# A gated linear attention layer and its feed-forward layer on eight cores: first two tiles by weight block, gated output in two buffers, two transposes by DMA

## The edit

The first two tiles are computed together, one weight block at a time. SG becomes two buffers. In tiles 1 to 14 the decayed keys are transposed by DMA from KD to KS, and in the second phase y by DMA from YB to YT; the copies of ScalarE go with them. The order of the chunk output, the gate logits and the V units inside a tile changes too, and in the second phase each product has a fixed pair of PSUM buffers. The conversions of the second phase's weights to bf16 move from tiles 2, 3, 4 to tiles 3, 6, 9.

```diff
-            SG = sb("SG", 4096, BF16)
+            SG = [sb("SG0", 4096, BF16), sb("SG1", 4096, BF16)]
...
-            YT = [sb2("YT0", 8 * 258, BF16), sb2("YT1", 8 * 258, BF16)]
+            YT = [sb2("YT0", 8 * 272, BF16), sb2("YT1", 8 * 272, BF16)]
...
+            def block_major(ps, w, xt, blk):
+                for tb in range(2):
+                    for kc in range(8):
+                        mm = E.matmul(ps[:, tb * 512:(tb + 1) * 512],
+                                      xt[:, kc * 256 + tb * 128:kc * 256 + tb * 128 + 128],
+                                      w[:, blk * 4096 + kc * 512:blk * 4096 + kc * 512 + 512],
+                                      start=(kc == 0), stop=(kc == 7))
+                return mm
...
             def state(j, s, h):
                 ps = py(j, f"st{h}")
-                E.wait_ge(s_ktc, 2 * s + h // 2 + 1)
+                if s == 0:
+                    E.wait_ge(s_ktc, h // 2 + 1)
+                else:
+                    E.wait_ge(s_kst[h // 2], 16 * s)
...
+            E.wait_ge(s_xt[0], 16)
+            E.wait_ge(s_wv[0], 16)
+            v_block(0, 0)
+            E.wait_ge(s_xt[1], 16)
+            v_block(1, 0)
+            E.wait_ge(s_gw, 32)
+            E.wait_ge(s_init, 2)
+            low_rank(0)
+            E.wait_ge(s_wv[1], 16)
+            v_block(0, 1)
+            E.wait_ge(s_z1b, 1)
+            gate_logits(py(0, "Z0"), 0)
+            gate_logits(py(0, "Z1"), 1)
+            v_block(1, 1)
...
+            k_unit(0, 1)
+            E.wait_ge(s_ez, 1)
+            scores(0, 0, 0)
...
+            E.wait_ge(s_wg[1], 16)
+            E.wait_ge(s_sg, 1)
+            g_block(0, 1)
+            state(1, 0, 0)
+            E.wait_ge(s_sg, 2)
+            g_block(1, 1)
+            state(1, 0, 1)
...
+            k_unit(1, 1)
+            E.wait_ge(s_su, 6)
+            chunk_out(1, 0, 0)
+            E.wait_ge(s_wg[2], 16)
+            E.wait_ge(s_ke, 3)
+            g_block(0, 2)
+            E.wait_ge(s_su, 8)
+            chunk_out(1, 0, 1)
+            E.wait_ge(s_ke, 4)
+            g_block(1, 2)
+            E.wait_ge(s_wg[3], 16)
+            E.wait_ge(s_sg, 5)
+            g_block(0, 3)
+            E.wait_ge(s_og, 2)
+            chunk_out(1, 0, 2)
+            E.wait_ge(s_sg, 6)
+            g_block(1, 3)
+            E.wait_ge(s_og, 4)
+            chunk_out(1, 0, 3)
...
                 scores(j, s, 1)
+                chunk_out(j, s, 0)
                 E.wait_ge(s_vd, 2 * j + 1)
-                gate_logits(1)
-                chunk_out(j, s, 0)
+                gate_logits(PX[0], 1)
                 E.wait_ge(s_ez, 2 * j + 1)
-                v_unit(j, 1, False)
+                v_unit(j, 1)
                 E.wait_ge(s_pm, 2 * s + 2)
                 chunk_out(j, s, 1)
+                E.wait_ge(s_ez, 2 * j + 2)
+                v_unit(j, 2)
                 E.wait_ge(s_og, 8 * s + 2)
-                key_transposes(j, s, 0)
-                E.wait_ge(s_ez, 2 * j + 2)
-                v_unit(j, 2, False)
+                chunk_out(j, s, 2)
+                E.wait_ge(s_va, 2 * j + 1)
+                v_unit(j, 3)
                 E.wait_ge(s_og, 8 * s + 4)
-                chunk_out(j, s, 2)
-                E.wait_ge(s_ktc, 2 * s + 1)
-                key_transposes(j, s, 1)
-                E.wait_ge(s_va, 2 * j + 1)
-                v_unit(j, 3, False)
-                E.wait_ge(s_og, 8 * s + 6)
                 chunk_out(j, s, 3)
...
-            E.wait_ge(s_og, 8 * s + 6)
-            out_proj(1, 0, PR[2])
-            E.wait_ge(s_og, 8 * s + 8)
-            y_transposes(0, 0, PR[3])
-            E.wait_ge(s_u, 1)
-            y_transposes(0, 1, PR[0])
-            E.wait_ge(s_u, 2)
-            out_proj(1, 1, PR[1])
+            for tb in range(2):
+                E.wait_ge(s_og, 8 * s + (6 if YSLOT[(NT, "o2")] == tb else 8))
+                out_proj(1, tb, PR[2 + tb])
...
+            def gate_block(t, b):
+                E.wait_ge(s_gp, 2 * b + t + 1)
+                E.activation(SG[t][:, :].rearrange("p (a c) -> p a c", a=2)[:, :, b * 512:(b + 1) * 512],
+                             PX[t][:, :].rearrange("p (a c) -> p a c", a=2), AF.Silu).then_inc(s_sg, 1)
...
+            decay_k(1)
+            norm(1, 0, 0)
+            gate_block(0, 2)
+            norm(1, 0, 1)
+            gate_block(1, 2)
+            gate_block(0, 3)
+            norm(1, 0, 2)
+            gate_block(1, 3)
+            norm(1, 0, 3)
             for j in range(2, NT):
                 s = j - 1
                 low_rank_copy(j)
-                logits_exp(j, 0)
-                logits_exp(j, 1)
+                logits_exp(j, PX[1], 0)
                 norm(j, s, 0)
+                logits_exp(j, PX[0], 1)
...
+            load_xt(0)
+            load_v(0)
+            load_xt(1)
             E.dma_start(out=gw1[:, :], in_=gw1_d[:, :]).then_inc(s_gw, 16)
-            load_xt(0)
             E.dma_start(out=gw2[:, :], in_=gw2_d[:, :]).then_inc(s_gw, 16)
-            for b in range(4):
-                E.dma_start(out=WV[:, b * 4096:(b + 1) * 4096], in_=wv_d[b, :, :]).then_inc(s_wv[b], 16)
-                if b == 1:
-                    load_xt(1)
+            load_v(1)
+            load_v(2)
+            load_v(3)
...
                 if 0 < j < NT - 1:
-                    E.wait_ge(s_kp, 2 * j)
-                    E.wait_ge(s_gp, 4 * j)
+                    if j == 1:
+                        E.wait_ge(s_gp, 7)
+                    else:
+                        E.wait_ge(s_kp, 2 * j)
+                        E.wait_ge(s_gp, 4 * j)
                     load_xt(j + 1)
...
+                if 0 < j < NT - 1:
+                    E.wait_ge(s_st, 4 * j)
+                    for hp in range(2):
+                        E.wait_ge(s_kd, 2 * j + hp + 1)
+                        E.dma_start_transpose(out=KS[:, hp * 1024:(hp + 1) * 1024].rearrange("p (k t) -> p k t", k=8),
+                                              in_=KD[:, hp * 1024:(hp + 1) * 1024]).then_inc(s_kst[hp], 16)
...
+            def transpose_y(i):
+                wait(E, s_xk, i - 1)
+                wait(E, s_cy, i)
+                for tb in range(2):
+                    E.wait_ge(s_yb, 2 * i + tb + 1)
+                    E.dma_start_transpose(out=YT[i % 2][:, :].rearrange("p (k t) -> p k t", k=8)[:, :, 16 + tb * 128:144 + tb * 128],
+                                          in_=YB[:, tb * 1024:(tb + 1) * 1024]).then_inc(s_yt[i % 2], 16)
+
+            for i in range(NT):
+                if i + 2 < NT:
+                    load_o(i + 2)
+                    load_x(i + 2)
+                transpose_y(i)
```

More of the change, by code:

```diff
@@ L173, in tensor_program, with tok_major @@
         def tensor_program(E):
-            def tok_major(ps, w, sw, xt, tb, half, first):
+            def tok_major(ps, w, xt, tb, half):
                 for ng in range(2):
                     blk = half * 2 + ng
-                    if first:
-                        E.wait_ge(sw[blk], 16)
                     for kc in range(8):
                         mm = E.matmul(ps[:, ng * 512:(ng + 1) * 512],
+                                      xt[:, kc * 256 + tb * 128:kc * 256 + tb * 128 + 128],
[6 more added lines that the diff above has]
+                        mm = E.matmul(ps[:, tb * 512:(tb + 1) * 512],
                                       xt[:, kc * 256 + tb * 128:kc * 256 + tb * 128 + 128],
@@ L232, in chunk_out, with key_transposes @@
                 mm.then_inc(s_o, 1)
[L234 to L238, removed]
+            def key_transposes(hp):
+                ps = py(1, f"kt{hp}")
+                E.wait_ge(s_kd, hp + 1)
+                for c4 in range(4):
+                    for sk in range(2):
                         c = (hp * 4 + c4) * 256 + sk * 128
-                        mm = E.matmul(ps[:, sk * 512 + c4 * 128:sk * 512 + (c4 + 1) * 128],
-                                      KD[:, c:c + 128], ident[:, :], start=True, stop=True)
+                        mm = E.matmul(ps[:, c4 * 256 + sk * 128:c4 * 256 + sk * 128 + 128], KD[:, c:c + 128],
+                                      ident[:, :], start=True, stop=True)
                 mm.then_inc(s_kt, 1)
@@ L262, in low_rank, with gate_logits, v_unit, q_unit @@
                 mm.then_inc(s_z1, 1)
-            def gate_logits(half):
+            def gate_logits(ps, half):
                 for m4 in range(4):
                     m = half * 4 + m4
-                    mm = E.matmul(PX[1 - half][:, m4 * 256:(m4 + 1) * 256], gw2[:, m * 128:(m + 1) * 128],
+                    mm = E.matmul(ps[:, m4 * 256:(m4 + 1) * 256], gw2[:, m * 128:(m + 1) * 128],
                                   z1b[:, :], start=True, stop=True)
                 mm.then_inc(s_z, 1)
-            def v_unit(j, n, first):
-                return tok_major(PX[n % 2], WV, s_wv, XT[j % 2], n % 2, n // 2, first).then_inc(s_vp, 1)
+            def v_unit(j, n):
```

(176 more changed lines are left out.)

179 lines of the change are left out of this document (85 added, 94 removed).

## What the kernel has to compute

```python
q = heads(x @ Wq, DK) * scale
k = heads(x @ Wk, DK)
v = heads(x @ Wv, DV)
gk = heads(jax.nn.log_sigmoid(x @ gk_w1 @ gk_w2 + gk_b2) / GATE_NORM, DK)
# scan over time, per head:
#   S = S * exp(g_t)[..., None] + k_t[..., None] * v_t[..., None, :];  o_t = q_t @ S
g = (x @ Wg).reshape(B, L, N_HEADS, DV)
rms = o * jax.lax.rsqrt(jnp.mean(o * o, axis=-1, keepdims=True) + EPS)
o = rms * g_norm_w * (g * jax.nn.sigmoid(g))
y = layernorm(x + o.reshape(B, L, VALUE_DIM) @ Wo)

y_prev = jnp.concatenate([zeros, y[:, :-1, :]], axis=1)
xr = mu_r * y + (1.0 - mu_r) * y_prev
xk = mu_k * y + (1.0 - mu_k) * y_prev
r = jax.nn.sigmoid(xr @ W_r)
k_act = jnp.square(jax.nn.relu(xk @ W_k))
out = layernorm(y + r * (k_act @ W_v))
```

## Baseline

| what | before |
| --- | --- |
| median time of 3 runs | 1566.15 us |
| the profiled execution's own time / its span (core 7) | 1563.98 us / 1562.5 us |
| spans of the 8 cores | 1556.9 to 1562.5 us |
| TensorE (PE) busy | 1469.0 us, 94% of the span |
| VectorE (DVE) / ScalarE (ACT) / GpSimd busy | 788.7 / 632.8 / 99.1 us |
| share of PE in the chain that ended last | 82% |
| 0 to 147 us (tiles 0 and 1): PE busy, DMA share | 108.2 us, 0.69 |
| 147 to 975 us: PE busy | 799.95 us of 828 |
| 975 to 1562 us: PE busy | 560.86 us of 587 |

### Profiler output for the unedited kernel

The page is one execution under the profiler, slowest core; times in us unless marked ns, Lnnn a source line. Parts: engine busy times, 40 slices in busy tenths (PEclk is TensorE's granted clock), DMA queues, the critical chain, the costliest instruction groups (busy, mean ns, idle before and its releaser), DMA issues.

```text
span 1562.5 us, 23644 instructions; the slowest of 8 cores (1556.9 to 1562.5 us)
## 1 busy us (share of the span) xinstructions
PE 1469.0 (94%) x8848; PEld 836.8 (54%) x8848; DVE 788.7 (50%) x1336; ACT 632.8 (41%) x944; POOL 99.1 (6%) x103
## 2 busy tenths in 40 slices
PE   4979999999999999999999999999999999999995
PEld 1535556556556546546646646455555555555553
DVE  2343555555455455455455453455555555445553
ACT  1143553453453353353363361443343444444332
POOL 3001000000000000000000000000000000000000
PEclk9989999999999999999999999999999999999998
DMA  9953564311121120121121129932334332322001
GB/s 159 167 97 61 88 88 68 75 46 37 41 57 25 41 61 21 41 61 21 41 61 28 35 71 226 250 81 82 81 84 101 107 87 82 108 82 81 28 28 54
DMA packets 104658, 119.41 MB, mean 76 GB/s; under 512 B 69409, under 2 KB 85921, under 8 KB 102434
## 3 DMA queue, kind: packets, MB, share of 16 engines
q1 hardware_dynamic: 95346, 73.42, 18.3%
q0 software_dynamic: 9200, 44.47, 14.5%
HBM read 91.04 MB, written 44.04 MB: 86 GB/s over the span
## 4 chain that ended last, share of the span: by engine, by line
PE 82%; DVE 6%; ACT 5%; issue 4%; DMA 1%; POOL 0%; another core or an unknown queue 0%; ACTq 0%; DVEq 0%; POOLq 0%
PE PX L181 22%; PE PX L193 14%; PE PX L413 7%; PE PY L413 6%; DVE F L715 4%; PE PY L468 4%; PE PY L511 4%; PE PY L487 4%; PE PX L487 4%; PE PX L511 4%; PE PX L468 4%; PE PY L250 3%; PE PY L224 2%; ACT F L557 2%; DMA WV<-wv 1%
## 5 line engine op out<-in xcount | busy, mean ns | idle before, releaser
L181 PE MATMUL PX<-WV,XT 128*128 128x512 bf16 x1024 | 234.0, 383 | 5.7 <-DMA WV<-wv 5.7
L181 PE MATMUL PX<-WG,XT 128*128 128x512 bf16 x1024 | 233.1, 382 | 3.6 <-ACT SG L577 2.7
L709 DVE SCALAR_TENSOR_TENSOR SG<-PY,rms,SG 128x512 bf16<-128x512 f32 x128 | 89.7, 743 | 185.9 <-ACT rms L535 185.9
L181 PEld LDWEIGHTS PX<-WG,XT 128*128 128x128 bf16 x1024 | 100.6, 98 | 127.1 <-issue 8.2
L181 PEld LDWEIGHTS PX<-WV,XT 128*128 128x128 bf16 x1024 | 98.8, 98 | 119.4 <-issue 10.6
L724 DVE SCALAR_TENSOR_TENSOR S<-S,EAC,PY 128x512 f32<-128x512 f32 x120 | 84.3, 743 | 100.9 <-PE PY L250 100.9
L413 PE MATMUL PX<-WO,OT 128*128 128x512 bf16 x544 | 119.0, 379 | 0.0
L193 PE MATMUL PX<-XT,WK 128*128 128x256 bf16 x1024 | 114.6, 273 | 1.8 <-DMA WK<-wk 1.8
L577 ACT ACTIVATE SG<-PX 128x1024 bf16<-128x1024 f32 x64 | 65.4, 1024 | 124.7 <-PE PX L181 124.5
L529 ACT ACTIVATE SQJ<-PY 128x512 bf16<-128x512 f32 x128 | 75.2, 593 | 97.3 <-PE PY L228 96.3
L193 PE MATMUL PX<-XT,WQ 128*128 128x256 bf16 x1024 | 114.4, 273 | 0.0
(11 more groups left out here) (103 smaller groups left out, 2023.3 us busy)
## 6 DMA issues: line engine op xcount, KB each, us to landing
o_scr<-SG SPq DMA_DIRECT2D x64, 256.0 KB, 2.3
XB<-x SPq DMA_DIRECT2D x16, 1024.0 KB, 5.6
out<-W POOLq DMA_DIRECT2D x16, 1024.0 KB, 4.4
XT<-xt POOLq DMA_DIRECT2D x16, 512.0 KB, 6.2
WS<-wo SPq DMA_DIRECT2D x16, 512.0 KB, 5.1
WV<-wv POOLq DMA_DIRECT2D x4, 1024.0 KB, 28.2
WG<-wg POOLq DMA_DIRECT2D x4, 1024.0 KB, 76.5
wo_scr<-WSB SPq DMA_DIRECT2D x16, 256.0 KB, 3.9
```

The lines of the kernel that those rows point to most:

```text
L181: mm = E.matmul(ps[:, ng * 512:(ng + 1) * 512], xt[:, kc * 256 + tb * 128:kc * 256 + tb * 128 + 128], w[:, blk * 4096 + kc * 512:blk * 409 ...
L709: E.scalar_tensor_tensor(g, ps[:, tb * 512:(tb + 1) * 512], rms[:, 2 * h + tb:2 * h + tb + 1], g, ALU.mult, ALU.mult).then_inc(s_og, 1)
```

## Expected

The prediction took TensorE, busy for 94% of the span, to bound the kernel. Its terms summed as 1566 - 40 (tile loop) - 13 (second phase) - 12 (start) + 13 (between phases) = 1514 us; likeliest 1515, range 1495 to 1538.

## Timing with the edit

The kernel now needs 3.2% less time.

| | before | changed |
| --- | --- | --- |
| median time | 1565.85 us (4 runs) | 1515.47 us (4 runs) |
| ratio of the times | | 0.9676, 95% interval 0.9654 to 0.9698 |
| the profiled execution: span of the slowest core | 1562.5 us | 1512.0 us |
| PE / DVE / ACT busy | 1469.0 / 788.7 / 632.8 us | 1432.5 / 778.8 / 585.1 us |

Some executions run in a slower state with a lower granted clock (one of the four of each kernel, 1825.58 and 1727.17 us, and three of the ten of the kernel with keys back on TensorE in the old slots, whose other seven have a median of 1565.3 us), and the medians given as measured count them while the ratios don't.

What follows compares the result with a forecast made beforehand.

Steps and rivals of the forecast that it cites:

- The tile loop, forecast -40 us: First phase, 14 tiles: key transposes and two waits leave TensorE, 12.6 + 21.8 + 5.9, about 40 us gained.
- 12.6 us of key transposes: Tile loop: the key transposes hold TensorE for 0.9 us a tile, saved over 14 tiles.
- 21.8 us of waits for the second gated head: Tile loop: the chunk output's wait should end, since it now needs only the first gated head.
- 5.9 us of waits for the V copy: Tile loop: the gate logits' wait should end, since a chunk output goes between.
- The second phase, forecast -13 us: Second phase: y transposes leave TensorE, 0.9 us a tile over 15 tiles; their DMA stays hidden in a 35 us iteration.
- Between the phases, forecast +13 us: Between phases: first y's DMA transposes queue behind loads on SyncE; first WR matmul moves from 996.98 to about 1010.
- The start, forecast -12 us: Start, TensorE idle 39 of 147 us: tile 1's 6.1 us waits and some first waits go; 12 us gained.
- the table loads: Start, tile 1: Silu and Ln/Exp tables now alternate and give some of the gain back; no size given.
- The way to a slower kernel, 1600 us,: Second phase: 256 KB transposes each hold SyncE's queue 15 us, needing 41 us per 35 us iteration; slower had chance 0.07.

## Review

### Why the total was right, and which steps were not

The kernel became 3.2% faster, 1565.85 to 1515.47 us, and the main cause is one dependence in the tile loop: the third chunk output of a tile now waits for the first gated head and no longer for the second, which VectorE makes behind a 4.77 us scan. With only that wait put back (for the third and fourth outputs), and all else of the change kept, the kernel took 1565.6 us, the time of before. The forecast of 1515 us came from four terms. Its nearness is in part luck: the loop gave 2.9 us more than forecast and the gap took 1.4 us less, while the start gave 6.1 us and the second phase 1.1 us less. The terms stand so:

**The tile loop, forecast -40 us, measured -42.9 (808.7 to 765.8, median of the cores).** The size held, the split did not. The forecast added 12.6 us of key transposes, 21.8 us of waits for the second gated head and 5.9 us of waits for the V copy, as if each could be had alone. They can't. In the table, "second head" and "first head" tell which gated head the third output of a tile waits for:

| keys | third output waits for | tile loop | kernel |
| --- | --- | --- | --- |
| kernel before, TensorE | second head | 808.7 us | 1565.9 us |
| new order of the tile, TensorE | second head | 817.0 | 1565.3 |
| new order, DMA | second head | 816.6 | 1565.6 |
| new order, TensorE, other PSUM slots | first head | 781.1 | 1530.4 |
| new order, DMA (the change) | first head | 765.8 | 1515.5 |

While the wait stands, the third output starts when the second head is gated, at the end of a chain of Exp, norm and Ln on ScalarE and the scan on VectorE, and the DMA of the keys is worth 0.4 us: the time that TensorE saves before that output, it waits. With the wait gone TensorE sets the pace (busy 763.57 of 764.6 us of the changed kernel's loop), and the same DMA is worth 15.3 us. The wait's removal is worth 36 us with the keys on TensorE and 51 with them on the DMA.

The new order with the old slots and the keys on TensorE is 8 us slower than the kernel before. Some 3 us are 14 tiles of 57.77 us where they took 57.58: the second Exp now comes behind the first norm, and Ln, scan and second head start 0.2 us later. The rest is the clock. The new start leaves it at half when the loop begins, which makes the first tile some 1.6 us longer than the others (in the changed kernel too, 56.1 us against 54.5), and behind the longer wait it falls to half again in two or three tiles, for some 1.5 us each; in the kernel before it never does in the loop.

Why the wait went is the rotation of two PSUM buffers: with the first key transposes between the second and third outputs, the third falls into the second head's buffer. The DMA takes them out of the rotation, but the order of the slots alone did it too. The second SG buffer alone isn't the cause, since the kernel with only the wait back has it and gains nothing; whether the gain could be had with one buffer wasn't tried. Nor is it ScalarE's lighter load, since with the keys on TensorE, their copies on ScalarE and the other slots the loop took 781.1 us.

The Trainium skill, "VectorE: DVE Perf Modes", section "Rules for kernel authors", advises TensorE for a 128x128 transpose if the destination may be PSUM. By that rule the keys, which the kernel before transposed into PSUM, had better stayed on TensorE. Here their move gains where TensorE is the limit (15.3 us), is worth nothing where it isn't (0.4 us), and for y it came out even.

**The second phase, forecast -13 us, measured -11.9 (563.8 to 551.9).** The forecast took 15 tiles of y transposes at 0.9 us off TensorE, with their DMA hidden, and that held: an iteration takes 34.61 us where it took 35.51, and TensorE waits for no transpose in them. The fixed PSUM pairs weren't tried by themselves, but the 0.90 us leave nothing for them.

**Between the phases, forecast +13 us, measured +11.6 (41.4 to 53.0).** The forecast had the transposes of the first y stand in SyncE's queue behind a large load. The mechanism held: y of tile 0 was ready at 938.6 but its transposes were issued at 947.6, behind a transposing load that held SyncE's queue for 14.6 us. With these transposes issued ahead of that load, the gap shrank by 6.9 us and the kernel took 1506.9 us. The other 4.7 us stay even then, with a DMA among the weights' loads in TensorE's place; they weren't split further. With y back on TensorE in the whole second phase the gap was 41.4 us, the tiles cost 563.5, and the kernel took 1513.8 us: the DMA of y earned nothing in all.

**The start, forecast -12 us, measured -5.9 (146.0 to 140.1).** This term was mis-sized, and the total hid it. In five other kernels with the same start the stage ended at 138.0 to 139.1 us, so its gain is 6 to 8 us, half to two thirds of the forecast. Two things were missed. First, the Silu blocks and norms that alternate on ScalarE at the end of tile 1 put a Silu of 1.02 us and two table loads of 1.28 us before the last gated head, and the scores of tile 2 waited for it, 4.5 us in the profiled core and 2.0 to 4.6 in the others. The forecast named the table loads but gave them no size. With the last norm moved ahead of the last Silu block the scores started 3 to 5 us sooner, and the kernel took 1512.2 us. Second, the matmuls of the second half of K started at 70.5 to 73.0 us, against 69.3 to 70.2 before, and in all cores but one they waited for WK. Why WK lands about 2 us later wasn't tried, and what that costs the start wasn't measured. The 1.6 us of the loop's first tile come from this start too, though the loop bears them.

**The way to a slower kernel, 1600 us,** was that a transpose of 256 KB from SBUF would hold the queue for 15 us, so that the queue would need 41 us per iteration. In the trace two of them hold it for 2.6 to 6.1 us in the running second phase. The 15 us of the large load were read in the stretch in which the weights are loaded; later the same load holds the queue for about 5 us. Even by its own terms the sum was high: twice 15.35 us and a running load of about 5 us make some 36 us and not 41.

### What to carry to other kernels

When several results share two PSUM buffers in turn, write down which earlier result each one waits for: an entry more or less in the rotation changes that, and here it decided 36 to 51 us, while the transposes themselves were worth 15 us at the most. Work taken off the busiest engine was worth its time only where no wait stood behind it, so remove the wait first, then the work, and price them in that order. A transpose moved to a queue takes its place behind the loads in that queue: look at the first use after a change of phase.

### What the runs showed of the hardware

A transposing DMA held the queue that issued it for longer while weights were being loaded: the load of 1 MB held SyncE's queue for 14.6 us then and for 4.7 us at 1025.0. With two transposes of 256 KB issued ahead of that load, they held it for 9.7 us in the slowest core, where in the running second phase two of them held it for 4.6 us. The changed kernel's queue, later in the second phase:

```profile
1025.02 4.74 SPq L993 DMA_TRANSPOSE OT<-o_scr  x1
1029.87 0.52 SPq L998 DMA_DIRECT2D XB<-x  x1
1031.10 4.60 SPq L1023 DMA_TRANSPOSE YT<-YB  x2
```

A wait can be dearer than its row. With the wait for the second gated head put back, a tile took 3.31 us longer, where the rows of idle time give 2.55 and 0.43 us; behind each wait the next start was some 0.17 us later than the idle time tells. And in two to six tiles of each core the granted clock fell to half behind the wait of 2.5 to 2.8 us, for some 1.5 us more in such a tile. In the kernel before, whose waits there were of 1.5 to 1.8 us, it never fell in the loop.

Between the phases the same is seen. After the 15.6 us of idle time the first 32 WR matmuls took 9.04 us, where later groups of 32 take 7.07, and the granted clock of that stretch is 0.76, that is, partly at 1.2 and partly at 2.4 GHz. But the kernel before needed 8.75 us for these 32 after a wait of only 2.0 us, with a granted clock of 0.81 there, so of the new wait's cost only 0.3 us is of this kind. The Trainium skill, "TensorE: Matmul & The Clock Gate", section "Part 1: The HAM clock gate", describes these two levels and the fall after idle time; the trace agrees. Busy times by stretch, the changed kernel and then the kernel before:

```profile
960.00:969.00 9.00, 8.72 (x32) 3.56 (x33) 5.29 (x15) 2.96 (x3) 0.69 (x1) 0.76 0.37 124
```

```profile
997.00:1006.00 9.00, 9.00 (x36) 3.94 (x37) 6.21 (x17) 2.41 (x4) 0.69 (x1) 0.81 0.96 198
```
